# One slot of a gated-attention and token-mixing block in another order: keys-by-values in 128 columns ahead of the projections, one transfer more, linear attention behind the rotary product

## The chip, the cores and the metric

The kernel runs on one core of a Trainium2 chip. The metric is the device time of one execution in microseconds (us), the median of several runs. A profile of one execution shows every instruction with its engine, line, start and length. The engines are PE (TensorE matmuls; PEld its weight loads), DVE (VectorE), ACT (ScalarE), POOL (GpSimd) and SP (SyncE), which here only issues transfers; SPq and ACTq are the queues on which SP and ACT issue them.

## The reference, cut to what matters

The input is 16 sequences of 256 tokens with 128 features. Each token row is normalised, and two branches are added to the input: a gated attention with a quadratic part inside groups of 64 tokens and a linear part over the whole sequence, and a token-mixing feed-forward part.

```
x0 = layernorm(x)
# attention branch, xa = layernorm(x0) * ln1_w + ln1_b
qk   = silu(xa @ Wqk.T + bqk);  v = silu(xa @ Wv.T + bv);  gate = silu(xa @ Wg.T + bg)
quad_q, lin_q, quad_k, lin_k = rope(qk * gamma[i] + beta[i])      # 32 features each
quad = relu(quad_q @ quad_k.T / 64 + bias)**2 @ v                 # in groups of 64 tokens
lin  = lin_q @ (lin_k.T @ v / 256)                                # over the sequence of 256
attn = layernorm((gate * (quad + lin)) @ Wo.T + bo) * ln2_w + ln2_b
# feed-forward branch
xr, xk = mixes of x0 with the token before it (mu_r, mu_k)
ffn = sigmoid(xr @ W_r.T) * (relu(xk @ W_k.T)**2 @ W_v.T)
out = x + attn + ffn
```

## The kernel before, in words

The tokens are worked in 8 units of 512 (two sequences, 4 tiles of 128 tokens). Every engine has its own program, written out by hand in the order in which it runs; they meet only through semaphores. One pass of the loop over `u` is called a slot here. In slot u the kernel does the attention core of unit u and the projections of unit u+1, and it normalises the output of unit u-1. PE goes through a slot in this order: scores(u), transposes(u+1), mix_keys(u), receptance(u), project_qk(u+1), keys_by_values(u), quadratic(u), linear(u), rotary_heads(u+1), project_gate(u+1), mix_values(u), project_output(u), project_values(u+1).

The parts that the change touches are these.

- **keys_by_values(u)** (PE, L1020) multiplies the linear keys `lk` of 32 features by the values `v`, 256 columns at a time. Each sequence's result is computed twice, into two strips of 32 partitions of the bank `p_kv`, so that the sum lies at partitions 0 to 63 for one sequence and 64 to 127 for the other.
- **high_kv(u)** (ACT, L801) reads both strips of a sequence at once and writes their rounded copy into `kvs`, partitions 0 to 63; **low_kv(u)** (DVE, L540) writes the rounding error into partitions 64 to 95. Against it stand the linear queries `lqs` in three strips too: the rounded one (**high_queries**, inside move_heads, ACT, L736), the rest (**low_queries**, POOL, L342), and the rounded one again, copied by a transfer from ACT's queue (**copy_queries**).
- **linear(u)** (PE, L1037) adds `kvs` times `lqs` onto the quadratic part in `p_att`. **gate(u)** (DVE, L551) multiplies `p_att` by the gate into `gated`, in two halves of 512 columns, one for each half of the 256 features; project_output(u) (PE, L1058) needs both.
- **rotary_heads(u+1)** (PE, L966) writes the four heads of the next unit into the bank of `p_kv`, which low_kv(u) must have read; its input `Z` comes from silu_qk (ACT, L724) and rotary_inputs (POOL, L331).
- **rescale** (DVE, L509), **steps** (POOL, L324) and **mix** (DVE, L517 and L522) make the feed-forward inputs of unit u+1. **stats** and **variances** (DVE, from L433) take the statistics of a unit to come, **out_norm** (DVE, from L565) and **output** (DVE, L579) normalise unit u-1 and add the rest, **linear_keys** (DVE, L534) transposes the linear keys, **low_part** (DVE, L502) makes the low part of the projections' input, **flip_ratios** (DVE, L496) a small transposition for the ratios that SP sends through memory and back.
- SP issues, in a slot: the store of unit u-1, the four small stores and the spreading load of the ratios of unit u+2, and the load of unit u+4.

## Time and the profile before

| what | value |
|---|---|
| median of 3 runs | 126.53 us (126.26 to 127.02) |
| the profiled execution | 126.52 us, of which the span from the first to the last instruction is 124.7 us |
| PE busy | 116.5 us, 93% of the span |
| DVE, ACT, POOL busy | 97.9, 92.9, 83.7 us |

Busy time counts the length of instructions that may overlap; where an engine is held up shows in the chain of work that ended last, which goes back from the last instruction, at each step to what released it, or to the instruction ahead of it on its engine.

### The profile page before, as it was taken

The numbers are of one execution on the slowest core, as the hardware profiler recorded it, in microseconds if no ns is written. First come the engines' busy times: TensorE is split into PE (matmuls) and PEld (weight loads), VectorE is DVE, ScalarE is ACT, GpSimd is POOL, SyncE is SP. The second block draws the span as 40 slices with busy tenths as digits, with TensorE's granted clock in tenths as the row PEclk, the third lists the DMA queues.
The fourth block names the chain that finished last, engine by engine and source line by source line (L and its number), as shares of the span: only waits on it lengthen the run. The fifth ranks groups of instructions, "written<-read, shape, count | busy, mean of one in ns | idle before, by whom it ended". The sixth has DMA issues, their size and how long they took to land.

```text
span 124.7 us, 2947 instructions
## 1 busy us (share of the span) xinstructions
PE 116.5 (93%) x932; PEld 92.3 (74%) x932; DVE 97.9 (79%) x327; ACT 92.9 (74%) x193; POOL 83.7 (67%) x101
## 2 busy tenths in 40 slices
PE   6998949999999999999999999999999999999940
PEld 2465836799688977797689968897779768977930
DVE  0869699989967998879967996799884896587582
ACT  0647957699988798878889698879887883978140
POOL 5579358889793996489675969399648736566040
PEclk9999999999999999999999999999999999999999
DMA  3965330002330511124021502030113002101102
GB/s 105 294 121 160 116 105 8 0 21 58 113 92 1 143 47 33 56 74 118 0 84 30 165 0 87 6 105 3 50 39 80 25 0 84 26 0 34 50 0 87
DMA packets 12208, 8.18 MB, mean 66 GB/s; under 512 B 2081, under 2 KB 10786, under 8 KB 12194
## 3 DMA queue, kind: packets, MB, share of 16 engines
q1 hardware_dynamic: 10672, 6.80, 19.0%
q10 hardware_dynamic: 1522, 1.20, 3.9%
q8 instruction: 7, 0.11, 0.4%
q14 instruction: 7, 0.06, 0.1%
HBM read 5.36 MB, written 2.11 MB: 60 GB/s over the span
## 4 chain that ended last, share of the span: by engine, by line
PE 81%; DVE 2%; ACT 1%; issue 0%; DVEq 0%
PE ps L1028 13%; PE ps L1058 12%; PE ps L1020 6%; PE ps L999 6%; PE ps L1009 6%; PE ps L1047 5%; PE ps L966 5%; PE ps L941 4%; PE ps L939 4%; PE ps L938 4%; PE ps L991 3%; PE ps L1037 3%; PE ps L934 3%; PE ps L977 3%; PE ps L978 3%; PE ps L976 3%
## 5 line engine op out<-in xcount | busy, mean ns | idle before, releaser
L342 POOL TENSOR_TENSOR lqs<-qb,lqs 32x512 fp32r<-32x512 f32 x8 | 10.1, 1267 | 13.5 <-ACT lqs L736 11.9
L1028 PEld LDWEIGHTS ps<-a,v 128*128 128x128 f32 x128 | 14.9, 191 | 3.3 <-issue 3.3
L1028 PE MATMUL ps<-a,v 128*128 128x128 f32 x128 | 16.4, 281 | 0.0
L1058 PE MATMUL ps<-wo,gated 128*128 128x128 f32 x128 | 15.7, 276 | 0.1
L1058 PEld LDWEIGHTS ps<-wo,gated 128*128 128x128 f32 x128 | 14.9, 192 | 0.3 <-issue 0.3
L331 POOL TENSOR_TENSOR Z<-s,cst 64x512 f32<-64x512 f32 x7 | 8.8, 1264 | 7.7 <-ACT s L724 7.7
L551 DVE TENSOR_TENSOR gated<-ps,g 128x512 f32<-128x512 f32 x14 | 9.0, 686 | 6.0 <-PE ps L1037 6.0
L766 ACT ACTIVATE v<-ps 128x512 f32<-128x512 f32 x16 | 9.3, 592 | 5.2 <-PE ps L978 4.5
L294 POOL TENSOR_TENSOR rstd<-var,mhalf 128x8 f32<-128x8 f32 x7 | 12.0, 1717 | 1.6 <-DVE var L462 1.6
L938 PE MATMUL ps<-xhi,whi 128*128 128x512 f32 x24 | 12.9, 537 | 0.0
L1009 PEld LDWEIGHTS ps<-w,xr 128*128 128x128 f32 x64 | 8.4, 191 | 3.8 <-issue 3.7
L748 ACT ACTIVATE g<-ps,pbias 128x512 f32<-128x512 f32 x16 | 10.8, 675 | 0.5
L534 DVE STREAM_TRANSPOSE lk<-ps 32x128 f32<-32x128 f32 x32 | 10.2, 320 | 1.0
L351 POOL TENSOR_TENSOR xb<-X,row 128x512 f32<-128x512 f32 x8 | 10.3, 1281 | 0.0
L999 PE MATMUL ps<-xk,w 128*128 128x512 f32 x16 | 8.4, 604 | 1.7 <-DVE xk L517 1.7
L710 ACT ACTIVATE xa<-X,shift,rstd 128x128 f32<-128x128 f32 x24 | 9.8, 481 | 0.0
L976 PE MATMUL ps<-whi,xhi 128*128 128x256 f32 x32 | 9.6, 301 | 0.0
L324 POOL TENSOR_TENSOR step<-xnT 128x512 f32<-128x512 f32 x8 | 8.3, 1037 | 1.9 <-DVE xnT L489 1.9
L941 PE MATMUL ps<-xlo,whi 128*128 128x512 f32 x24 | 9.6, 399 | 0.0
L365 POOL TENSOR_TENSOR rest<-ffn,xb 128x512 f32<-128x512 f32 x7 | 9.0, 1282 | 0.8
L939 PE MATMUL ps<-xhi,wlo 128*128 128x512 f32 x24 | 9.4, 393 | 0.0
L732 ACT ACTIVATE kb<-ps 32x512 f32<-32x512 f32 x8 | 4.7, 591 | 6.2 <-PE ps L966 6.2
(108 smaller groups left out, 316.9 us busy)
## 6 DMA issues: line engine op xcount, KB each, us to landing
X<-in_x SPq DMA_DIRECT2D x7, 256.0 KB, 4.1
Q<-ratio_rows SPq DMA_DIRECT2D x7, 256.0 KB, 3.4
out_y<-Y SPq DMA_DIRECT2D x7, 256.0 KB, 2.2
lqs<-lqs ACTq DMA_DIRECT2D x8, 64.0 KB, 2.0
ratio_rows<-qT SPq DMA_DIRECT2D x28, 0.5 KB
w<-in_weights SPq DMA_DIRECT2D x1, 320.0 KB, 10.0
w<-in_weights SPq DMA_DIRECT2D x1, 288.0 KB, 3.7
row<-in_rows ACTq DMA_DIRECT2D x1, 192.0 KB, 5.8
```

Source lines behind the costliest of these rows:

```text
L294: pool.tensor_tensor(rstd[n % 2][:], var[n % 2][:], mhalf[:], ALU.pow).then_inc(rstd_ready, 1)
L351: pool.tensor_tensor(xb[:], X[u % NX][:], ln2b.unsqueeze(1).to_broadcast([P, NT, D]), ALU.add).then_inc(xb_ready, 1)
L534: dve.transpose(lk[q4 * BLOCK:(q4 + 1) * BLOCK, :, :], by_token[:, q4, :, :]).then_inc(lk_ready, 1)
L748: act.activation(g[n % 2][:, c, :], p_g[:, c, :], ACT.Silu, bias=pbias[:, c:c + 1]).then_inc(g_ready, 1)
L938: pe.matmul(dst, whi[:, at:at + P], xhi[:], start=True, stop=False)
L939: pe.matmul(dst, wlo[:, at:at + P], xhi[:], start=False, stop=False)
L941: return pe.matmul(dst, whi[:, at:at + P], xlo[:], start=False, stop=True)
L976: pe.matmul(dst, xhi[:, at], whi[:, wv], start=False, stop=False, skip_group_check=True)
L999: pe.matmul(p_k, w[:, W_K:W_K + D], xk[:].rearrange("p b n -> p (b n)"), start=True, stop=True).then_inc(k_done, 1)
L1009: last = pe.matmul(p_r[:, tile(t)], xr[:].rearrange("p b n -> p (b n)")[:, tile(t)], w[:, W_R:W_R + D], start=True, stop=True)
L1028: pe.matmul(p_att[:, c, tile(t)], v[:, t, c * P:(c + 1) * P], a2[:, t, :], start=(t == 0), stop=False, skip_group_check=True)
L1058: last = pe.matmul(bank[:, tile(t)], gated[:, c, tile(t)], wo[:, c, :], start=False, stop=(c == EC - 1), skip_group_check=True)
```

## The change

keys_by_values writes each product once, 128 columns at a time: the four strips of `p_kv` hold two sequences times two halves of the columns. high_kv and low_kv take one strip each, four instructions in place of two, of 32 partitions and 128 columns. The second strip of `kvs`, which high_kv wrote before, is now copied by a transfer from SP's queue (copy_kv), in the last slot by an ACT instruction; linear waits for it. PE does keys_by_values ahead of project_qk, project_gate right behind that, and rotary_heads ahead of linear. gate works by sequences, in four pieces of 256 columns, and project_output starts when the two pieces of the first sequence are there. On DVE mix(u+1) stands ahead of gate(u), and stats and variances of unit u+3 stand behind low_kv(u) (before: of unit u+2, ahead of out_norm(u-1)). On ACT high_kv stands ahead of silu_qk, silu_gate follows it, and the linear queries are written behind the value biases. On POOL low_queries, ratios, rstds and residuals take other places. Ahead of the loop, DVE does one linear-key transposition and the copy of the transposed input first, and three of the key transpositions after mix(0).

```diff
@@ sync
+            def copy_kv(u):
+                sp.wait_ge(kvh_ready, NB * EC * (u + 1))
+                sp.dma_start(kvs[QK:2 * QK, :, :].bitcast(F32), kvs[0:QK, :, :].bitcast(F32)
+                             ).then_inc(kv_copied, 16)
...
                 if u:
                     store(u - 1)
-                if u + 2 < units:
+                if u < final:
+                    copy_kv(u)
+                if u == 0:
+                    store_ratio(2)
+                    spread_ratio(2)
+                if u and u + 2 < units:
                     store_ratio(u + 2)
                     spread_ratio(u + 2)
@@ gpsimd
+            for u in range(1, units):
+                rstd3s(u - 1)
+                low_queries(u, rstd3_ready, u)
                 if u + 2 < units:
                     shifts(u + 2)
                     half_ratios(u + 2)
...
+                    ratios(u + 2)
+                squares(u)
+                if u + 1 < units:
                     rotary_inputs(u + 1)
                     steps(u + 1)
...
+                if u + 3 < units:
+                    rstds(u + 3)
...
+                residuals(u)
                 if u + 1 < units:
...
                     rests(u)
@@ vector
             def low_kv(u):
                 for b in range(NB):
...
+                    for c in range(EC):
+                        at = slice((EC * b + c) * QK, (EC * b + c + 1) * QK)
+                        wide = slice(c * P, (c + 1) * P)
+                        dve.wait_ge(kvh_ready, EC * (NB * u + b) + c + 1)
+                        dve.scalar_tensor_tensor(out=kvs[2 * QK:3 * QK, b, wide], in0=p_kv[at, 0:P],
...
             def gate(u):
...
+                dve.wait_ge(att_done, EC * (u + 1))
+                for b in range(NB):
+                    at = slice(b * SEQ, (b + 1) * SEQ)
+                    for c in range(EC):
+                        dve.tensor_tensor(gated[:, c, at], p_att[:, c, at], g[u % 2][:, c, at], ALU.mult
...
             normalize_mixed()
+            linear_keys(0, (0,))
+            transposed_mixed()
             flip_ratios(1)
             normalize(1)
-            transposed_mixed()
-            linear_keys(0, (0, 1, 2))
             mix(0)
...
                 else:
-                    if u + 2 < units:
-                        stats(u + 2)
-                        variances(u + 2)
                     out_norm(u - 1)
-                    linear_keys(u, (0, 1))
+                    linear_keys(u, (0, 1, 2, 3))
                     if u + 1 < units:
                         low_part(u + 1)
-                    linear_keys(u, (2, 3))
-                    if u + 1 < units:
                         rescale(u + 1)
                     output(u - 1)
                     low_kv(u)
+                    if u + 2 < units:
+                        flip_ratios(u + 2)
+                    if u + 3 < units:
+                        stats(u + 3)
+                        variances(u + 3)
                 if u + 1 < units:
+                    mix(u + 1)
                     gate(u)
...
                     feed_forward(u)
+                    if u == 0:
+                        stats(3)
+                        variances(3)
@@ scalar
                 for b in range(NB):
-                    act.activation(kvs[0:2 * QK, b, :], p_kv[2 * b * QK:2 * (b + 1) * QK, 0:E],
-                                   ACT.Identity, scale=1.0 / SEQ).then_inc(kvh_ready, 1)
+                    for c in range(EC):
+                        at = slice((EC * b + c) * QK, (EC * b + c + 1) * QK)
+                        act.activation(kvs[0:QK, b, c * P:(c + 1) * P], p_kv[at, 0:P], ACT.Identity,
+                                       scale=1.0 / SEQ).then_inc(kvh_ready, 1)
...
                 keys_relu(u)
-                sigmoid(u)
+                high_kv(u)
                 if u + 1 < units:
                     silu_qk(u + 1)
-                high_kv(u)
+                    silu_gate(u + 1)
+                sigmoid(u)
@@ tensor
                 for t in range(2):
                     for b in range(NB):
-                        for r in (2 * b, 2 * b + 1):
-                            last = pe.matmul(p_kv[r * QK:(r + 1) * QK, 0:E], lk[:, 2 * b + t, :],
-                                             v[:, 2 * b + t, :], start=(t == 0), stop=(t == 1))
+                        for c in range(EC):
+                            last = pe.matmul(p_kv[(EC * b + c) * QK:(EC * b + c + 1) * QK, 0:P],
+                                             lk[:, 2 * b + t, :], v[:, 2 * b + t, c * P:(c + 1) * P],
+                                             start=(t == 0), stop=(t == 1))
...
                 receptance(u)
+                keys_by_values(u)
                 if u + 1 < units:
                     project_qk(u + 1)
-                keys_by_values(u)
+                    project_gate(u + 1)
                 quadratic(u)
-                linear(u)
                 if u + 1 < units:
                     rotary_heads(u + 1)
-                    project_gate(u + 1)
+                linear(u)
                 mix_values(u)
```

On PE, in the middle of slot 1 before, receptance is followed by the three rows of project_qk, keys_by_values (`ps<-v,lk`), quadratic (`ps<-a2,v`), linear (`ps<-lqs,kvs`) and rotary_heads (`ps<-Z,heads`); project_gate and mix_values come next.

```order
L1009 MATMUL ps<-w,xr 128x128 x4
L938 MATMUL ps<-xhi,whi 128x512
L939 MATMUL ps<-xhi,wlo 128x512
L941 MATMUL ps<-xlo,whi 128x512
L1020 MATMUL ps<-v,lk 32x256 x8
L1028 MATMUL ps<-a2,v 128x128 x8
L1037 MATMUL ps<-lqs,kvs 128x256 x4
L966 MATMUL ps<-Z,heads 128x512
```

In the changed kernel the same stretch ends, behind the last row of project_gate, so:

```order
L963 MATMUL ps<-xlo,whi 128x512
L1052 MATMUL ps<-a2,v 128x128 x8
L988 MATMUL ps<-Z,heads 128x512
L1065 MATMUL ps<-lqs,kvs 128x256 x4
L1075 MATMUL ps<-wf,kact 128x128 x4
L1088 MATMUL ps<-wo,gated 128x128 x8
```

What moved: keys_by_values (now L1043, 32x128) and the nine rows of the two projections stand ahead of quadratic, and between linear and project_output (`ps<-wo,gated`) only mix_values (`ps<-wf,kact`) is left; before, rotary_heads and project_gate stood there as well.

On DVE, in a slot before, low_kv (`kvs<-ps,kvs`) is followed by gate, flip_ratios, mix (xk, xr), feed_forward and the statistics of the next unit, which end where out_norm (`st2<-ps`) begins.

```order
L540 SCALAR_TENSOR_TENSOR kvs<-ps,kvs 32x256 x2
L551 TENSOR_TENSOR gated<-ps,g1 128x512 x2
L496 STREAM_TRANSPOSE qT1<-q 128x32
L517 SCALAR_TENSOR_TENSOR xk<-step,vec,xnT 128x512
L522 SCALAR_TENSOR_TENSOR xr<-step,vec,xnT 128x512
L559 SCALAR_TENSOR_TENSOR ffn<-rt,ps 128x512
L433 BN_STATS st<-X0 128x6 x4
L454 BN_AGGR mv0<-st 128x2 x4
L460 TENSOR_SCALAR var0<-mv0 128x4
L462 TENSOR_SCALAR var0<-mv0 128x4
L467 TENSOR_SCALAR minus0<-mv0 128x4
L565 BN_STATS st2<-ps 128x6 x4
```

In the changed kernel, from low_kv on:

```order
L558 SCALAR_TENSOR_TENSOR kvs<-ps,kvs 32x128 x4
L511 STREAM_TRANSPOSE qT0<-q 128x32
L448 BN_STATS st<-X1 128x6 x4
L469 BN_AGGR mv1<-st 128x2 x4
L475 TENSOR_SCALAR var1<-mv1 128x4
L477 TENSOR_SCALAR var1<-mv1 128x4
L482 TENSOR_SCALAR minus1<-mv1 128x4
L532 SCALAR_TENSOR_TENSOR xk<-step,vec,xnT 128x512
L537 SCALAR_TENSOR_TENSOR xr<-step,vec,xnT 128x512
L570 TENSOR_TENSOR gated<-ps,g0 128x256 x4
L578 SCALAR_TENSOR_TENSOR ffn<-rt,ps 128x512
L584 BN_STATS st2<-ps 128x6 x4
```

What moved: flip_ratios, the statistics and mix stand between low_kv and gate, and behind feed_forward out_norm follows at once.

On SP, in a slot of the changed kernel, the copy of `kvs` stands behind the store of the output and ahead of the ratios; before there was no such row.

```order
L246 DMA out_y<-Y0 128x4x128
L241 DMA kvs<-kvs 32x512
L229 DMA ratio_rows<-qT1 4x32 x4
L235 DMA Q1<-ratio_rows 128x512
L220 DMA X1<-in_x 128x4x128
```

What moved: one issue more, behind the store, so every row below it is issued that much later.

## Rows read from the trace of the kernel before

**Rows 1.** The profile page: busy time of the engines.

```profile
PE 116.5 (93%) x932; PEld 92.3 (74%) x932; DVE 97.9 (79%) x327; ACT 92.9 (74%) x193; POOL 83.7 (67%) x101
```

**Rows 2.** The chain that ended last: start, length, what. Slots 0, 1, 4.

```profile
26.71 1.79 PE ps L1058 x16
...
40.29 1.79 PE ps L1058 x16
...
59.91 0.23 PE ps L938
...
60.61 1.00 PE ps L1020 x16
61.61 1.98 PE ps L1028 x16
63.59 0.48 PE ps L1037 x4
...
66.31 0.89 PE ps L1047 x8
67.20 1.79 PE ps L1058 x16
...
70.41 0.61 PE ps L991 x16
...
73.36 0.23 PE ps L938
```

**Rows 3.** The same chain in the last slot.

```profile
116.31 0.49 PE ps L1037 x4
116.93 0.77 DVE gated L677 x2
...
117.83 2.04 PE ps L1058 x16
```

**Rows 4.** Timeline of ACT, then POOL, slot 4: start, length, instruction.

```profile
60.67 0.68 ACT L724 ACTIVATE s<-ps,pbias 64x512 f32<-64x512 f32 x1
61.68 0.78 ACT L801 ACTIVATE kvs<-ps 64x256 fp32r<-64x256 f32 x2 [0.33 <-PE ps L1020]
...
61.43 1.26 POOL L331 TENSOR_TENSOR Z<-s,cst 64x512 f32<-64x512 f32 x1 [1.07 <-ACT s L724]
62.66 1.04 POOL L324 TENSOR_TENSOR step<-xnT 128x512 f32<-128x512 f32 x1
```

**Rows 5.** Timeline of DVE, end of slot 4 and slot 5.

```profile
67.95 0.86 DVE L433 BATCH_NORM_STATS2 st<-X 128x6 f32<-128x128 f32 x4
...
69.53 0.88 DVE L565 BATCH_NORM_STATS2 st<-ps 128x6 f32<-128x128 f32 x4
...
74.40 1.12 DVE L579 SCALAR_TENSOR_TENSOR Y<-ps,rstd,rest 128x128 f32<-128x128 f32 x4
75.55 0.87 DVE L540 SCALAR_TENSOR_TENSOR kvs<-ps,kvs 32x256 fp32r<-32x256 f32 x2
```

**Rows 6.** DMA issues: count, size of each, median us to landing.

```profile
out_y<-Y SPq DMA_DIRECT2D x7, 256.0 KB, 2.2
lqs<-lqs ACTq DMA_DIRECT2D x8, 64.0 KB, 2.0
```

**Rows 7.** Timeline of DVE, from ahead of the loop into slot 0.

```profile
13.38 0.21 DVE L496 STREAM_TRANSPOSE qT<-q 128x32 f32<-128x32 f32 x1 [1.09 <-POOL q L317]
...
14.51 0.69 DVE L489 COPY xnT<-ps 128x512 f32<-128x512 f32 x1
15.23 1.02 DVE L534 STREAM_TRANSPOSE lk<-ps 32x128 f32<-32x128 f32 x3
16.35 0.75 DVE L517 SCALAR_TENSOR_TENSOR xk<-step,vec,xnT 128x512 f32<-128x512 f32 x1
17.02 0.75 DVE L522 SCALAR_TENSOR_TENSOR xr<-step,vec,xnT 128x512 f32<-128x512 f32 x1
...
20.33 0.69 DVE L509 TENSOR_TENSOR xnT<-ps,Q 128x512 f32<-128x512 f32 x1
```

More of the change, by code:

```diff
@@ L397, in _ @@
             steps(1)
-            for u in range(units):
-                if u + 2 < units:
-                    rstds(u + 2)
-                if u:
-                    rstd3s(u - 1)
-                    residuals(u)
+            rstds(2)
+            shifts(2)
+            half_ratios(2)
+            ratios(2)
+            rests(0)
+            rstds(3)
+            for u in range(1, units):
+                rstd3s(u - 1)
+                low_queries(u, rstd3_ready, u)
                 if u + 2 < units:
@@ L407, in _ @@
                     half_ratios(u + 2)
[L408 removed]
+                    ratios(u + 2)
+                squares(u)
+                if u + 1 < units:
                     rotary_inputs(u + 1)
                     steps(u + 1)
[L411 to L414 removed]
+                if u + 3 < units:
+                    rstds(u + 3)
+                else:
+                    pool.wait_ge(mix_ready, 2 * min(u + 2, units))
+                residuals(u)
                 if u + 1 < units:
[L416 to L419 removed]
                     rests(u)
@@ L660, in _ @@
                     low_kv(u)
+                    if u + 2 < units:
[3 more added lines that the diff above has]
+                        variances(u + 3)
                 if u + 1 < units:
+                    mix(u + 1)
                     gate(u)
-                    if u and u + 2 < units:
-                        flip_ratios(u + 2)
-                    mix(u + 1)
                     if u == 0:
@@ L668, in _ @@
                     feed_forward(u)
+                    if u == 0:
+                        stats(3)
+                        variances(3)
             u = final
-            dve.wait_ge(g_ready, EC * (u + 1))
-            dve.wait_ge(o_done, u)
-            dve.wait_ge(att_done, EC * (u + 1))
-            for b in range(NB):
-                at = slice(b * SEQ, (b + 1) * SEQ)
-                for c in range(EC):
-                    dve.tensor_tensor(gated[:, c, at], p_att[:, c, at], g[u % 2][:, c, at], ALU.mult
-                                      ).then_inc(gated_ready, 1)
+            gate(u)
             feed_forward(u)
@@ L850, in _ @@
             move_heads(0)
+            high_queries(0)
             for u in range(units):
@@ L1033, in linear @@
                 pe.wait_ge(lq_copied, 16 * (u + 1))
-                pe.wait_ge(kv_ready, NB * (u + 1))
+                pe.wait_ge(kv_ready, NB * EC * (u + 1))
+                if u < final:
+                    pe.wait_ge(kv_copied, 16 * (u + 1))
+                else:
+                    pe.wait_ge(last_kv_copied, 1)
                 for c in range(EC):
@@ L1052, in project_output @@
                 share = NT // len(banks)
-                for h, bank in enumerate(banks):
-                    pe.wait_ge(obias_ready, u + h + 1)
-                    pe.wait_ge(gated_ready, EC * (u + 1 + h))
-                    for t in range(h * share, (h + 1) * share):
-                        for c in range(EC):
-                            last = pe.matmul(bank[:, tile(t)], gated[:, c, tile(t)], wo[:, c, :],
-                                             start=False, stop=(c == EC - 1), skip_group_check=True)
-                    last.then_inc(o_done, 1)
+                for t in range(NT):
+                    h = t // share
+                    if t % share == 0:
+                        pe.wait_ge(obias_ready, u + h + 1)
+                    if t % HT == 0:
+                        pe.wait_ge(gated_ready, EC * (NB * u + t // HT + 1))
+                    for c in range(EC):
+                        last = pe.matmul(banks[h][:, tile(t)], gated[:, c, tile(t)], wo[:, c, :],
+                                         start=False, stop=(c == EC - 1), skip_group_check=True)
+                    if t % share == share - 1:
+                        last.then_inc(o_done, 1)
             warm_up()
```

43 lines of the change are left out of this document (16 added, 27 removed).

## The prediction

> **What bounds the kernel now.** I read the page first: PE is busy for 93% of the span, no other engine for more than 79% [rows 1]. Busy time says little by itself, so I went to the chain that ended last. From slot 0 to the last slot it is PE's own work without a gap: keys_by_values ends where quadratic starts (60.61 + 1.00 = 61.61), quadratic where linear starts, and project_qk of slot 4 stands at 59.91, that of slot 5 at 73.36 [rows 2]. A slot costs 13.45 us, all of it matmuls. So whatever is taken off PE in a slot is worth its full time, until something else in the slot becomes longer than PE's round. The profiled execution took 126.52 us, the median of the runs is 126.53, so the sum can be made against either.
>
> **keys_by_values in 128 columns.** 16 records take 1.00 us now [rows 2]. The records of project_output have 128 columns and take 1.79/16 = 0.112 each when they run one behind the other. 16 of twice the width would take 3.6 in that way, so the four strips run side by side, in four rounds: 4 x 0.224 = 0.90, and 0.10 ahead of the first. With 128 columns: 4 x 0.112 + 0.10 = 0.55. The low bound is half, 0.50; the high bound 0.74, on a straight line between these 16 records of 256 columns and the 16 of scores with 64, which take 0.61. I take 0.57, a saving of 0.43 us in each slot.
>
> **PE's round after the change.** Between linear and project_output rotary_heads and project_gate stood before: linear ended at 63.59 + 0.48 = 64.07 and the output began at 67.20, so gate had 3.13 us of cover. Now only mix_values (0.89) is there. The last slot already gates by sequences with nothing else in between: linear ends at 116.80, the first two pieces run from 116.93 for 0.77, the output starts at 117.83, 1.03 us after linear [rows 3]. So 0.89 becomes 1.03 and PE's round is 13.45 - 0.43 - 0.89 + 1.03 = 13.16 us, if DVE is free at once when linear ends.
>
> **The round through ACT, POOL and DVE.** DVE now does mix(u+1) ahead of gate(u), so gate waits for whatever mix waits for. I follow it from the start of gate(u-1). First the output starts 0.90 later [rows 3]; then come the output 1.79 and the values (68.99 to 70.41) 1.42; from scores to the end of receptance 70.41 to 73.36, 2.95; keys_by_values 0.57 [rows 2]: 7.63 to its end. Then high_kv, which now stands ahead of silu_qk: it starts 0.07 after the product, and was two instructions of 0.39 each, the second starting only when the first was over [rows 4]. Four of half the width cost between 0.78 (all by columns) and 1.56 (nothing by columns). I take the middle, 1.17, for a piece that is part fixed and part columns. Then `s` 0.68, 0.08 to POOL (60.67 + 0.68 to 61.43), `Z` 1.23 until `step` starts, `step` 1.04 [rows 4], 0.03 to DVE, mix 1.42 (16.35 to 17.02 + 0.75) [rows 7]. The sum is 7.63 + 0.07 + 1.17 + 0.68 + 0.08 + 1.23 + 1.04 + 0.03 + 1.42 = 13.35, from which I take some 0.05 because `s` starts as the last piece of high_kv ends its pass: 13.3 us. With the bounds of high_kv it is 12.9 to 13.7. This is longer than PE's 13.16 and sets the slot: it gives back a third of what keys_by_values saves.
>
> The Trainium skill prices the pieces of high_kv otherwise: "VectorE: DVE Perf Modes", section on the TRN2 errata, gives ScalarE from PSUM 172 cycles plus one per element at 1.2 GHz, which is an estimate of 0.25 us for 128 columns, and for 256 0.36 where the row has 0.39. By it four pieces are 1.0, this round 13.13, and PE's 13.16 would set the slot, 0.7 us less in all.
>
> **DVE's own round.** From the start of gate: 0.90 + 1.79 to the end of the output and 0.04 more; from out_norm to low_kv 69.53 to 75.55, 6.02 us without a gap [rows 5]; low_kv; flip_ratios 0.2 [rows 7]; the statistics 67.95 to 69.53, 1.58; mix 1.42. low_kv was 0.87 for two; four pieces cost 0.87 to 1.74. The four 128-column pieces of output, on the same kind of instruction, take 1.12 or 0.28 each [rows 5]; without overlap some 0.31, so 1.24. The round is 2.73 + 6.02 + 1.24 + 0.2 + 1.58 + 1.42 = 13.2 (12.8 to 13.7). It lies just below the others: it is hidden, and with dear pieces it is not. Gating in quarters lengthens gate by about 0.15 in all, but behind gate and feed_forward DVE waits for the end of the output anyway.
>
> **The copy of kvs.** SP issues it behind the store of unit u-1, which waits for output(u-1). Both are ready about 1.2 us after keys_by_values ends; a store takes 2.2 to land, the 64 KB copy of the queries 2.0 [rows 6]. The copy lands between 1.2 + 2.0 = 3.2 after keys_by_values (as if alone) and 1.2 + 2.2 + 2.0 = 5.4 (only after the store has landed). I take 3.7, nearer to the first, since both are on their way together and most of either's time is the same for 64 and 256 KB. linear comes 0.70 + 4.70 - 0.48 = 4.92 after it (project_qk 59.91 to 60.61; quadratic, rotary_heads and project_gate from 61.61 to 66.31 without linear's 0.48) [rows 2]. So the cover is 1.2 us. Behind the copy SP issues the ratios and the load; DVE needs the ratios only in the next slot. At the far end linear would be 0.5 late.
>
> **Slots 0 and 1.** Ahead of the loop the copy into `xnT` waited behind flip_ratios and four normalisations (13.38 to 14.51, after a wait of 1.09 for `q`) [rows 7]. Now it comes ahead of them, at about 13.0; `step` is ready at 14.85 and mix(0) starts about 14.9 in place of 16.35. PE gains 1.45 there. But the three transpositions (1.02) now stand behind low_part, ahead of keys_by_values, and ahead of rescale(1): from the end of mix(0), 17.77, to rescale at 20.33 there were 2.56 us of DVE work; now it is 2.56 + 0.70 from 16.3, so rescale ends at 20.25. project_gate(1) waits for it, now ahead of quadratic: from 20.4 it is 4.70 to the end of linear, 25.1, and the output starts at 26.1 where it started at 26.71 [rows 2]. 0.6 is left. Then DVE, after gate(0) from 25.2 (two times 0.77 less the overlap, 1.35), flip 0.2, feed_forward 0.6 (instructions of this width take 0.69, and overlap a little) and the statistics of unit 3 (1.58), comes to out_norm(0) at 28.95, a microsecond after the output ended. Its own chain, 6.02 + 1.24 + 0.2 + 1.58 + 1.42, puts gate(1) at 39.4 and the output of slot 1 at 40.3, as before (40.29). So the first two slots gain nothing: what is won ahead of the loop is lost on DVE.
>
> **The last slot.** keys_by_values saves 0.43; the four pieces of high_kv and the ACT copy of the strip (about 0.55, an estimate between the 0.39 of 256 columns and the 0.68 of `s` with 512 [rows 4]) must fit under quadratic (1.98), 0.07 + 1.17 + 0.05 + 0.55 = 1.84, and nearly do. I count 0.38.
>
> **Sum.** Slots 2 to 6 give 5 x (13.45 - 13.3) = 0.75, the last 0.38, the first two 0: 126.5 - 1.13 = 125.4 us.
>
> **The rivals.**
>
> 1. The pieces are cheap and PE's round of 13.16 sets the slots, and the 0.6 of slot 0 survives because DVE's chain in slot 1 is shorter than I count. That gives 0.6 + 5 x 0.29 + 0.43 = 2.5: 124.0 us. For it speaks that I took the middle for high_kv; against it that the two pieces of high_kv did not overlap and that DVE's 6.02 us have no gap.
> 2. The loop's gain is eaten whole: a round of 13.45 by some 0.15 more on the way from high_kv to mix, or a copy that lands 0.2 to 0.5 late. Only the last slot gains: 126.1 to 126.5 us. For it speaks that three rounds lie within 0.2 of each other.
> 3. Slower: DVE becomes the bound. Its place is low_kv: if a piece of 128 columns costs what one of 256 does, 0.435, four take 1.74 and DVE's round is 13.7. Then slot 1 loses 0.5, slots 2 to 4, which have the statistics, 0.25 each: with the last slot's 0.38 that is 126.5 + 1.25 - 0.38 = 127.4. It decides from about 0.40 us a piece on. Against it stand the 0.28 of output's pieces. The Trainium skill has this as a rule: "TensorEngine Tiling (Array Packing)", section PSUM Bottleneck, says that tiling speeds up TensorE but not the emptying of PSUM. Here there are twice the instructions to empty the bank, and by that rule PE's 0.43 would be no gain at all; the trace of before, where PE never waits in the loop, can't show it.
>
> **How the numbers follow.** The forecast has a chance of 0.50 and a range of its own of 124.9 to 125.9; rival 1 0.20, rival 2 0.18, rival 3 0.12. The range of 8 in 10 goes from 124.2 to 127.0, which leaves out the far end of rivals 1 and 3. About 0.5% (0.63 us) is what a measurement of this kernel can tell from no change: faster than 125.9 are rival 1 and four fifths of the forecast, 0.60; the rest of the forecast and most of rival 2 lie within, 0.25; slower are rival 3 and a bad case of rival 2, 0.15.
>
> **What would show it.** In the changed profile: keys_by_values at about 0.57 for 16 records; high_kv at about 1.17 for four; gate waiting for DVE's own mix and not for linear, and PE with a gap of 0.2 to 0.3 ahead of project_output in each slot; a distance of about 13.3 between equal places of slots 2 to 6; mix(0) at about 14.9 and PE waiting for rescale(1) near 20; out_norm(0) about 1 us after its output. The prediction is wrong if linear waits for the copy, if low_kv takes more than 1.5, or if the slots come out at 13.45 or more.

## The result and the profile after

The changed kernel is slower: 128.70 us median of 4 runs (128.19 to 128.94) beside 126.78 (126.26 to 127.08) for the kernel before on the same chip, a ratio of 1.013 with an interval of 1.009 to 1.018. The forecast was 125.4 us, with a range of 124.2 to 127.0 and a chance of 0.15 for slower. The profiled execution took 128.94 us with a span of 126.9. Here and below a median is of all executions, while a ratio leaves out the few that fell into a slower state of the chip (four of twelve in the last run on the start, one or none elsewhere).

The page shows PE busy for less time than in [rows 1], and the three other engines for more:

```profile
PE 115.8 (91%) x932; PEld 93.7 (74%) x932; DVE 103.1 (81%) x357; ACT 96.4 (76%) x210; POOL 86.2 (68%) x101
...
L1088 PE MATMUL ps<-wo,gated 128*128 128x128 f32 x128 | 16.2, 280 | 2.5 <-DVE gated L570 2.3
...
L816 ACT ACTIVATE kvs<-ps 32x128 fp32r<-32x128 f32 x32 | 8.6, 269 | 4.5 <-PE ps L1043 3.9
...
L558 DVE SCALAR_TENSOR_TENSOR kvs<-ps,kvs 32x128 fp32r<-32x128 f32 x32 | 9.2, 288 | 1.2 <-ACT kvs L816 0.2
...
kvs<-kvs SPq DMA_DIRECT2D x7, 64.0 KB, 2.0
```

PE, which waited for nobody in the loop, now waits 2.3 us for `gated` over the kernel. The timeline of PE from one output product to the next shows where: 0.4 us ahead of each output, and nowhere else in this slot.

```profile
54.31 2.02 PE L1088 MATMUL ps<-wo,gated 128*128 128x128 f32 x16 [0.38 <-DVE gated L570]
...
57.69 0.69 PE L1013 MATMUL ps<-qb,kb 128*64 128x64 f32 x16
...
60.65 0.65 PE L1043 MATMUL ps<-v,lk 128*32 128x128 f32 x16
61.22 0.50 PE L960 MATMUL ps<-xhi,whi 128*128 128x512 f32 x1
...
63.42 1.95 PE L1052 MATMUL ps<-a,v 128*128 128x128 f32 x16
65.20 1.02 PE L988 MATMUL ps<-Z,heads 128*128 128x512 f32 x2
65.66 1.04 PE L1065 MATMUL ps<-lqs,kvs 96*128 96x256 f32 x4
66.54 1.05 PE L1075 MATMUL ps<-wf,kact 128*128 128x128 f32 x8
67.99 0.80 PE L1088 MATMUL ps<-wo,gated 128*128 128x128 f32 x5 [0.39 <-DVE gated L570]
```

The timelines of the other engines in the same slot are the round that the prediction followed: ACT, POOL, DVE, and SP's queue.

```profile
61.36 1.15 ACT L816 ACTIVATE kvs<-ps 32x128 fp32r<-32x128 f32 x4 [0.40 <-PE ps L1043]
62.53 0.68 ACT L737 ACTIVATE s<-ps,pbias 64x512 f32<-64x512 f32 x1
...
63.30 1.27 POOL L343 TENSOR_TENSOR Z<-s,cst 64x512 f32<-64x512 f32 x1 [1.22 <-ACT s L737]
64.54 1.03 POOL L336 TENSOR_TENSOR step<-xnT 128x512 f32<-128x512 f32 x1
65.75 2.14 POOL L306 TENSOR_TENSOR rstd<-var,mhalf 128x8 f32<-128x8 f32 x1 [0.18 <-DVE var L477]
...
53.41 1.42 DVE L570 TENSOR_TENSOR gated<-ps,g 128x256 f32<-128x256 f32 x4
...
63.69 0.83 DVE L448 BATCH_NORM_STATS2 st<-X 128x6 f32<-128x128 f32 x4
...
64.97 0.63 DVE L475 TENSOR_SCALAR var<-mv 128x4 f32<-128x4 f32 x1
...
65.65 0.74 DVE L532 SCALAR_TENSOR_TENSOR xk<-step,vec,xnT 128x512 f32<-128x512 f32 x1
66.31 0.74 DVE L537 SCALAR_TENSOR_TENSOR xr<-step,vec,xnT 128x512 f32<-128x512 f32 x1
67.08 1.42 DVE L570 TENSOR_TENSOR gated<-ps,g 128x256 f32<-128x256 f32 x4
...
62.71 0.51 SPq L241 DMA_DIRECT2D kvs<-kvs  x1
```

`step` ends at 65.57 and mix starts at 65.65; gate starts behind mix at 67.08, 1.42 after the start of linear (65.66). In the run with gate ahead of mix, below, where gate waits for linear alone, it starts 1.18 after it. So gate is 0.24 late for the sake of mix.

**Where PE's slot goes.** In the timeline of PE I took the distance from the first product of each stage to that of the next, so a wait counts with the stage ahead of it. The stretch is the same in all: from one output product to the next, in the kernel before the one that ends with the output for which [rows 2] have 67.20 (67.04 in the timeline); each column names its start. The last five columns are experiments below.

| stage | before 53.59 | after 54.31 | order alone 53.83 | narrow alone 55.20 | narrow, early 54.65 | ACT's copy 54.50 | residual early 53.55 |
|---|---|---|---|---|---|---|---|
| output | 1.71 | 1.78 | 1.78 | 1.71 | 2.18 | 1.85 | 1.89 |
| values to mix_keys | 3.56 | 3.57 | 3.57 | 3.57 | 3.59 | 3.59 | 3.57 |
| receptance | 0.81 | 0.98 | 0.98 | 0.81 | 1.02 | 1.44 | 0.98 |
| keys_by_values | 1.00 | 0.58 | 1.00 | 0.57 | 0.57 | 0.57 | 0.57 |
| qk and gate | 2.67 | 2.20 | 2.20 | 2.68 | 2.60 | 2.21 | 2.20 |
| quadratic | 1.81 | 1.78 | 1.78 | 2.49 | 1.98 | 1.70 | 1.70 |
| linear and rotary | 1.02 | 1.34 | 1.34 | 1.01 | 1.22 | 1.41 | 1.41 |
| mix_values | 0.89 | 1.44 | 1.20 | 0.89 | 0.89 | 0.89 | 0.89 |
| slot | 13.45 | 13.67 | 13.85 | 13.72 | 14.06 | 13.66 | 13.22 |

keys_by_values gives its 0.43. qk and gate in one run give 0.47 more: in the kernel before, the first product behind rotary_heads is followed 0.64 later by the second (64.36, 65.00), and the second by the third after 0.23.

```profile
64.36 0.79 PE L938 MATMUL ps<-xhi,whi 128*128 128x512 f32 x1
65.00 0.39 PE L939 MATMUL ps<-xhi,wlo 128*128 128x512 f32 x1
```

Receptance and linear with rotary take back 0.17 and 0.32, where the next stage is now one of another kind of product. PE's own work in the slot is thus 13.67 - 0.55 = 13.12. But mix_values takes 1.44 to the output in place of 0.89, which is 0.55 of waiting, and the slot is 0.22 longer.

### The profile page after: what moved, and what is told of

The parts are those of the page before. It is cut to its first block and busy times, and to the rows that moved or that the text cites. A ratio compares the mean times of both kernels' runs of the same rounds, so it can differ in the third digit from the quotient of the medians.

```text
span 126.9 us, 3011 instructions
## 1 busy us (share of the span) xinstructions
PE 115.8 (91%) x932; PEld 93.7 (74%) x932; DVE 103.1 (81%) x357; ACT 96.4 (76%) x210; POOL 86.2 (68%) x101
## 5 line engine op out<-in xcount | busy, mean ns | idle before, releaser
L1088 PEld LDWEIGHTS ps<-wo,gated 128*128 128x128 f32 x128 | 14.9, 191 | 3.8 <-issue 3.8
L1052 PE MATMUL ps<-a,v 128*128 128x128 f32 x128 | 15.7, 276 | 0.0
L306 POOL TENSOR_TENSOR rstd<-var,mhalf 128x8 f32<-128x8 f32 x7 | 14.4, 2057 | 1.4 <-DVE var L477 1.4
L570 DVE TENSOR_TENSOR gated<-ps,g 128x256 f32<-128x256 f32 x32 | 11.3, 417 | 1.7 <-PE ps L1065 1.5
L816 ACT ACTIVATE kvs<-ps 32x128 fp32r<-32x128 f32 x32 | 8.6, 269 | 4.5 <-PE ps L1043 3.9
L384 POOL TENSOR_TENSOR rstd<-var,mhalf 128x4 f32<-128x4 f32 x7 | 7.1, 1019 | 6.8 <-DVE var L591 6.8
L584 DVE BATCH_NORM_STATS2 st<-ps 128x6 f32<-128x128 f32 x28 | 6.2, 285 | 5.7 <-PE ps L1088 5.7
L960 PE MATMUL ps<-xhi,whi 128*128 128x512 f32 x24 | 10.4, 432 | 0.2 <-DVE xnT L524 0.2
L763 ACT ACTIVATE g<-ps,pbias 128x512 f32<-128x512 f32 x16 | 10.1, 674 | 0.2 <-PE ps L963 0.2
L558 DVE SCALAR_TENSOR_TENSOR kvs<-ps,kvs 32x128 fp32r<-32x128 f32 x32 | 9.2, 288 | 1.2 <-ACT kvs L816 0.2
L770 ACT ACTIVATE ps<-row 128x512 f32<-128x512 f32 x16 | 9.0, 593 | 1.4 <-DVE gated L570 1.1
```

Of the source, the lines that this page charges most:

```text
L306: pool.tensor_tensor(rstd[n % 2][:], var[n % 2][:], mhalf[:], ALU.pow).then_inc(rstd_ready, 1)
L570: dve.tensor_tensor(gated[:, c, at], p_att[:, c, at], g[u % 2][:, c, at], ALU.mult).then_inc(gated_ready, 1)
L763: act.activation(g[n % 2][:, c, :], p_g[:, c, :], ACT.Silu, bias=pbias[:, c:c + 1]).then_inc(g_ready, 1)
L960: pe.matmul(dst, whi[:, at:at + P], xhi[:], start=True, stop=False)
L1052: pe.matmul(p_att[:, c, tile(t)], v[:, t, c * P:(c + 1) * P], a2[:, t, :], start=(t == 0), stop=False, skip_group_check=True)
L1088: last = pe.matmul(banks[h][:, tile(t)], gated[:, c, tile(t)], wo[:, c, :], start=False, stop=(c == EC - 1), skip_group_check=True)
```

## The experiments

Each result gives the median and its ratio to the kernel before on the same chip.

**The order alone.** The change with the wide keys_by_values, high_kv and low_kv of before, and no copy.

```diff
-                        for c in range(EC):
-                            last = pe.matmul(p_kv[(EC * b + c) * QK:(EC * b + c + 1) * QK, 0:P],
+                        for r in (2 * b, 2 * b + 1):
+                            last = pe.matmul(p_kv[r * QK:(r + 1) * QK, 0:E], lk[:, 2 * b + t, :],
...
-                if u < final:
-                    copy_kv(u)
```

> The changed kernel with the keys_by_values, high_kv and low_kv of before (256 columns, each product written twice, two pieces) and no copy of the strip at all; the new order of PE, ACT, DVE and POOL stays. Theory A: the order is what costs. keys_by_values is 0.43 longer, high_kv 0.4 shorter, so the round through ACT stays near 13.7, while PE's round with its wait for gate becomes 13.8: 13.7 to 13.85 a slot, median 129.3 to 130.3. Rival B (the transfer and the four pieces cost the time): without them the median falls to 126.5 to 127.5.

128.82 us, 1.014 (1.010 to 1.018); every slot 13.85. The order by itself costs 0.40 a slot; the narrow products give back 0.18 of their 0.43, for mix_values then waits 1.44 and not 1.20. The loop is as expected; the median is half a microsecond or more under that, on which see the next section.

**The narrow products alone**, in the order of before, with the strip copied by ACT.

```diff
+                act.wait_ge(kvh_ready, NB * EC * (u + 1))
+                act.activation(kvs[QK:2 * QK, :, :], kvs[0:QK, :, :].bitcast(F32), ACT.Identity
+                               ).then_inc(kv_copied, 1)
```

> The kernel before with only keys_by_values in 128 columns, high_kv and low_kv in four pieces, and the second strip of kvs copied by an ACT instruction in every slot; all orders as before, no transfer more. Theory A: PE is the bound there and the pieces fit under quadratic, so nearly the whole 0.43 of each of 8 slots is gained: slots of 13.0 to 13.1, median 123.2 to 124.2. Rival C (twice the instructions to empty the bank cost on ACT and DVE what PE saves): linear waits for them, slots at 13.4 or more, median 126 or more.

128.54 us, 1.010 (1.007 to 1.013); slots of 13.70 in the middle: rival C. Theory A falls. PE, ACT and DVE at the place, from three timelines:

```profile
65.22 0.71 PE L1048 MATMUL ps<-lqs,kvs 96*128 96x256 f32 x4 [0.44 <-DVE kvs L544]
...
62.88 1.15 ACT L806 ACTIVATE kvs<-ps 32x128 fp32r<-32x128 f32 x4
64.05 0.63 ACT L809 ACTIVATE kvs<-kvs 32x512 fp32r<-32x512 f32 x1
...
62.58 1.12 DVE L582 SCALAR_TENSOR_TENSOR Y<-ps,rstd,rest 128x128 f32<-128x128 f32 x4
63.73 1.24 DVE L544 SCALAR_TENSOR_TENSOR kvs<-ps,kvs 32x128 fp32r<-32x128 f32 x4
```

The bank is emptied by twice the instructions (1.15 and 1.24 where two wide ones took 0.78 and 0.87 [rows 4, 5]), and DVE's, which linear waits for, start only behind `output` (62.58 + 1.12). Quadratic, which now begins 0.43 earlier, no longer covers them: 2.49 in place of 1.81 to linear. This agrees with the rule of "TensorEngine Tiling (Array Packing)" in the Trainium skill, section PSUM Bottleneck, that the prediction gave to rival 3. In the order of before, then, the narrow products gain nothing.

**Narrow products, early, in the rest of the order of before.**

```diff
+                keys_by_values(u)
                 if u + 1 < units:
                     project_qk(u + 1)
-                keys_by_values(u)
...
-                sigmoid(u)
+                high_kv(u)
                 if u + 1 < units:
                     silu_qk(u + 1)
-                high_kv(u)
+                high_kv_copy(u)
+                sigmoid(u)
```

> The order of before with the narrow keys-by-values, as in the run of the narrow products alone, but keys-by-values stands ahead of the next sequence's qk product on TensorE; on ScalarE the four pieces come first, then the silu of qk, then the strip's copy (by ScalarE, no transfer), then the sigmoid; on VectorE all linear keys come ahead of the low part of the next transposes, and the low pieces ahead of the output. Theory A (the narrow products do save about 0.4 us on TensorE, and the run of them alone lost it because the bank was emptied too late for linear): in that run linear waited 0.44 us for pieces that began 0.1 us behind keys-by-values and ended behind the output; here keys-by-values ends about 0.85 us earlier and the pieces, the copy and the low pieces end about 0.3 us before linear's turn. The slot falls to 13.0 to 13.1 us, the wait of linear to under 0.1, and the median to 123.5 to 124.6 (before on the same chip about 126.8). Rival B (TensorE's round has no such slack, another wait takes its place: rotary for Z, or the gate): slots of 13.4 to 13.7 and a median of 126.3 to 128.5.

130.33 us, 1.028 (1.023 to 1.034); slots of 14.01 to 14.06, longer than even rival B had it. Theory A falls again, though of the 0.68 lost at quadratic 0.51 comes back. In the timelines of PE and ACT the values wait for their biases, which ACT, with 0.63 more of copying in its slot, writes late, and linear still starts 0.14 behind the end of that copy (64.64). The table has 0.47 more at the output and 0.17 at quadratic.

```profile
56.82 0.39 PE L985 MATMUL ps<-whi,xhi 128*128 128x256 f32 x1 [0.23 <-ACT ps L758]
...
64.78 0.71 PE L1049 MATMUL ps<-lqs,kvs 96*128 96x256 f32 x4
...
64.01 0.63 ACT L809 ACTIVATE kvs<-kvs 32x512 fp32r<-32x512 f32 x1
```

**Two more instructions on ACT**, in the changed kernel between high_kv and silu_qk.

```diff
                 high_kv(u)
                 if u + 1 < units:
+                    for i in range(2):
+                        act.activation(spare[:, 2 * u + i, :], ident, ACT.Identity)
                     silu_qk(u + 1)
```

> The changed kernel with two more instructions of 128x128 on ScalarE in each slot between the pieces of kvs and the silu of qk (they write a tile that nobody reads). Theory A (the round of the changed kernel runs through ScalarE's pieces, the silu, Z, step, mix and the gate, and nothing in it has slack): each slot grows by what the two take, 0.5 to 0.6 us, to 14.2 to 14.3, and the median by seven times that, to 132.2 to 133.0. Rival B (VectorE's or TensorE's own work sets the slot, and the chain has some slack): the slots grow by under 0.2 us and the median stays under 130.

131.26 us, 1.034 (1.027 to 1.042). In the timelines of ACT and PE the two take 0.52 (63.82 to 64.34); the slot grew by 0.48, from 13.67 to 14.15, and the wait for `gated` from 0.39 to 0.77. Theory A stands in its kind, though slot and median lie a little below its figures (14.2 to 14.3, 132.2 to 133.0): the round through high_kv, silu, Z, step, mix and gate sets the slot, with almost no slack.

```profile
63.82 0.51 ACT L887 ACTIVATE spare<-cst 128x128 f32<-128x128 f32 x2
64.34 0.68 ACT L738 ACTIVATE s<-ps,pbias 64x512 f32<-64x512 f32 x1
...
69.75 0.46 PE L1093 MATMUL ps<-wo,gated 128*128 128x128 f32 x2 [0.77 <-DVE gated L571]
```

**Gate ahead of mix** on DVE, in the changed kernel.

```diff
+                    gate(u)
                     mix(u + 1)
-                    gate(u)
```

> The changed kernel with one edit: on DVE gate(u) stands ahead of mix(u+1) again. Theory A (the slot is set by the round gate, output, values, keys_by_values, high_kv, silu_qk, rotary_inputs, steps, mix, gate, 13.66 us): gate now waits for linear alone, which ends about 0.3 us earlier than gate starts now; the slots come to about 13.4, PE's own round with one wait per slot for gate and the full latency of the first product behind that wait; the median falls by 7 x 0.26 = 1.8 to about 126.9. Rival B (the transfer for kvs and the new neighbours on DVE and POOL cost the time, not the order of mix and gate): the slots stay at 13.6 to 13.7, the median at 128.3 to 129.

130.31 us, 1.026 (1.023 to 1.029). The slots of the middle are 13.50 to 13.56, between the two theories, and the median is above both: the first slot took 15.03, the last but one 13.90, the last 11.20. mix_values takes 1.20 to the output, not 1.44, so the wait for mix is gone. But mix comes late behind gate, and the linear keys behind that: receptance, at the end of which PE waits for them, takes 1.06 to 1.11 in the middle and 2.28 in the first slot, not 0.98. In the middle slots the first half of mix also takes 1.15 to 1.20 and not 0.74, while POOL adds the residual, which the runs below take up. The rows are from the timelines of PE and DVE and from the groups of PE between 24 and 45 us (busy time, mean ns, idle time ahead):

```profile
66.29 1.04 PE L1065 MATMUL ps<-lqs,kvs 96*128 96x256 f32 x4
...
67.47 1.42 DVE L570 TENSOR_TENSOR gated<-ps,g 128x256 f32<-128x256 f32 x4 [0.95 <-PE ps L1065]
...
L1043 PE MATMUL ps<-v,lk 128*32 128x128 f32 x16 | 0.6, 277 | 1.2 <-DVE lk L549 1.2
```

**Gate ahead of mix, and rotary behind linear.** The same, and

```diff
                 quadratic(u)
+                linear(u)
                 if u + 1 < units:
                     rotary_heads(u + 1)
-                linear(u)
```

> The changed kernel with two edits: gate(u) ahead of mix(u+1) on DVE, and on PE linear(u) ahead of rotary_heads(u+1) again, so that rotary_heads and mix_values both lie between linear and project_output. Theory A: PE has 1.75 us of cover for the 1.03 that gate needs, waits no more, and runs its own sum of 13.45 - 0.43 = 13.0 a slot; median 123.8 to 124.6. Rival B (transfer and neighbours): linear, now 0.86 earlier, waits for the copy of kvs, slots at 13.4 or more, median 126.5 or more.

128.20 us, 1.008 (1.006 to 1.011): rival B. Behind the first slot (14.17) they take 13.66 to 13.77, one 13.05, one 13.34. Rotary now covers the gate, and the copy is uncovered; the timelines of PE, ACT and SP's queue show that SP issues it behind the store, and late. It isn't the only wait: keys_by_values waits for the linear keys four times, 1.4 us in all, and the first half of mix takes up to 1.86.

```profile
65.93 0.71 PE L1065 MATMUL ps<-lqs,kvs 96*128 96x256 f32 x4 [0.49 <-DMA kvs<-kvs]
...
61.43 1.16 ACT L816 ACTIVATE kvs<-ps 32x128 fp32r<-32x128 f32 x4 [0.39 <-PE ps L1043]
...
63.35 1.00 SPq L241 DMA_DIRECT2D kvs<-kvs  x1
```

**ACT issues the copy.** The same, and

```diff
+                if u < final:
+                    act.dma_start(kvs[QK:2 * QK, :, :].bitcast(F32), kvs[0:QK, :, :].bitcast(F32)
+                                  ).then_inc(kv_copied, 16)
```

> The run with gate first and rotary behind linear, with one more edit: ScalarE issues the copy of kvs itself, right behind its four pieces, in place of SP behind the store. In that run linear waited 0.5 us for the copy in most slots, whose issue began 0.75 us behind the last piece and took 1.0; the one slot in which it came in time took 13.05. Theory A (the late copy is what keeps those slots at 13.7): the copy lands about 2.0 after the pieces, some 0.5 before linear's turn; slots of 13.05 to 13.3, linear waits under 0.1, the median 125.0 to 126.4. Rival B (VectorE's own work, gate, a mix stretched beside POOL and the chain from the output statistics to the linear keys, takes the copy's place): keys-by-values waits for the linear keys, slots of 13.4 to 13.7, median 127.0 to 128.3.

127.53 us, 1.006 (1.003 to 1.010). Linear no longer waits in the slot of the table, but it is 13.66 still: rival B. The slots behind the first are 13.67, 13.66, 13.86, 13.46 and 13.22, so two are outside its 13.4 to 13.7. The timelines of PE, DVE and POOL show keys_by_values waiting for the linear keys; in DVE's mix ahead of them one half took 1.77 us while POOL added the residual.

```profile
61.38 0.65 PE L1038 MATMUL ps<-v,lk 128*32 128x128 f32 x16 [0.39 <-DVE lk L541]
...
55.43 1.77 DVE L529 SCALAR_TENSOR_TENSOR xr<-step,vec,xnT 128x512 f32<-128x512 f32 x1
...
55.02 1.64 POOL L355 TENSOR_TENSOR xb<-X,row 128x512 f32<-128x512 f32 x1
```

**The residual early on POOL.** The same, and

```diff
                 squares(u)
+                residuals(u)
                 if u + 1 < units:
                     rotary_inputs(u + 1)
                     steps(u + 1)
...
-                residuals(u)
```

> The run with ScalarE's own copy, with one more edit: POOL adds the residual (X and row into xb) ahead of Z and step, where it was idle, and not behind the power of the next statistics, where it ran beside VectorE's mix. In that run the second instruction of mix took 1.77 us in place of 0.74 whenever that addition ran, and keys-by-values waited 0.4 for the linear keys, which VectorE made too late. Theory A (the addition on POOL holds VectorE up, and that is what keeps those slots at 13.66): mix takes 1.42 again, keys-by-values doesn't wait, slots 2 to 6 take 13.05 to 13.25, the first slot stays near 14.2; median 124.8 to 126.0, 0.6 to 1.5% faster than the kernel before. Rival B (POOL's addition only moves the stretch, to the low pieces, the output or the statistics, or makes Z and step later): slots of 13.4 to 13.7 and a median of 126.8 to 127.8.

125.72 us (125.41 to 126.06), 0.991 (0.987 to 0.994): faster than both kernels. Mix takes 1.42 again, keys_by_values doesn't wait, and the slots behind the first are 13.22 to 13.24, as theory A has them. The timelines of PE, DVE and POOL:

```profile
60.00 0.65 PE L1036 MATMUL ps<-v,lk 128*32 128x128 f32 x16
...
54.40 0.75 DVE L527 SCALAR_TENSOR_TENSOR xr<-step,vec,xnT 128x512 f32<-128x512 f32 x1
...
64.55 1.01 DVE L472 TENSOR_SCALAR minus<-mv 128x4 f32<-128x4 f32 x1
...
61.39 1.30 POOL L355 TENSOR_TENSOR xb<-X,row 128x512 f32<-128x512 f32 x1
...
64.50 1.03 POOL L328 TENSOR_TENSOR step<-xnT 128x512 f32<-128x512 f32 x1
```

**The variances behind mix**, to free gate of the 1.01 us instruction above.

```diff
                         stats(u + 3)
-                        variances(u + 3)
                 if u + 1 < units:
                     gate(u)
                     mix(u + 1)
+                    if u and u + 3 < units:
+                        variances(u + 3)
```

> The run with the residual on POOL put early, with one more edit: VectorE takes the three small instructions that make the variances of a later unit behind mix and not ahead of gate. In that run the last two of them stood beside POOL's step, one took 1.01 us in place of 0.16, and gate began 0.2 to 0.3 late: slots of 13.22. Theory A (any of VectorE's instructions that reads and writes SBUF alone is held while POOL adds or multiplies, and moving these away frees gate): gate follows linear at once, slots 2 to 4 take 13.05, the median is 0.3 to 0.7 us under 125.7. Rival B (the three only fall beside another POOL instruction, or make the linear keys late): slots of 13.2 or more and a median of 125.6 or more.

127.98 us, 1.007 (1.004 to 1.010): rival B. Gate does follow linear, as theory A has it, but the slots with that edit are 13.78 to 14.11. POOL's power for that unit comes later and pushes `rest` behind it; in the timelines of DVE, POOL and PE `rest` now stands beside another small instruction of DVE, ahead of the linear keys. Nor was gate what made the output stage long: in two of these slots it still takes 1.85 and not 1.71, and there ACT ends the first half of the value biases at 56.83 (56.25 + 0.58), and the values start at 56.89. In the run with the residual early it is 55.38 and 55.44; so what its 13.22 has above 13.05 probably lies there, which no run tested.

```profile
58.79 1.09 DVE L581 TENSOR_SCALAR var<-mv 128x4 f32<-128x4 f32 x1
...
58.58 1.28 POOL L369 TENSOR_TENSOR rest<-ffn,xb 128x512 f32<-128x512 f32 x1
...
62.04 0.64 PE L1037 MATMUL ps<-v,lk 128*32 128x128 f32 x16 [0.51 <-DVE lk L539]
```

**The start.** Three runs changed it. DVE's order of before ahead of the loop, in the changed kernel:

> The changed kernel with VectorE's order ahead of the loop as it was before (flip of ratios and normalizing first, three linear keys ahead of the mix, one behind). Theory A (the new start gains little, because normalizing now runs beside a POOL instruction and is stretched): the first output product starts within 0.3 us of the changed kernel's 26.83, and the median within 0.4 of its 128.7. Rival B (the new start gains the 1.4 us that the prediction gave it at the mix, and something else loses it): the first output product starts 0.8 us or more later, and the median is 129.5 or more.

128.66 us, 1.016 (1.010 to 1.021), the median of the changed kernel. The first output product starts at 26.38, 0.45 earlier, which neither theory has; scores(0) itself began 0.99 earlier. From the first product of scores(0) to the first output product it takes 12.56, the changed kernel 12.02 (14.81 to 26.83), the kernel before 12.26 (14.29 to 26.55). So in the profiles the new start gains 0.54 up to the first output, of which the medians show nothing.

The same edit in the run with ACT's copy:

> The same, and VectorE's order ahead of the loop as before the change. In the changed kernel that edit alone brought the first output product 0.45 us forward. Theory A (the start is independent of the slots): the first output product at 26.1 to 26.3, slots as in the run beside it, the median 0.2 to 0.5 us under that run's. Rival B (what is won ahead of the loop is lost in the first slot, where VectorE is behind anyway): the output products of slot 1 and later start within 0.15 us of that run's.

128.41 us, 1.014 (1.007 to 1.021): 0.9 above its neighbour in the median, though the intervals overlap. The first output product came 0.58 later, the second 0.31: neither theory.

In the run with the residual early, feed_forward ahead of the flip of the ratios in the first slot:

> The same, and in the first slot VectorE does feed_forward ahead of the flip of the ratios, for which it waited 0.37 us. Theory A (VectorE's chain from the first gate to the linear keys of unit 1 sets the first slot): the wait for the ratios goes, the first slot is 0.2 to 0.4 shorter, the median 0.2 to 0.4 under the run beside it. Rival B (POOL's rest and power wait for the same ratios and the statistics come no earlier): no difference beyond 0.15.

126.53 us, 0.992 (0.988 to 0.997): no gain, and neither theory. The first slot is 15.03 in place of 14.29; the ratios come later, DVE's rescale waits 1.15 for them, and the qk and gate products take 3.40 and not 2.20.

## Why the prediction was wrong

**Where the loop stands.** In the profiles the time from scores(0) to the last output product is 103.54 before (14.29 to 117.83) and 104.49 after (14.81 to 119.30): 0.95 longer, where 1.13 shorter was forecast. It is made of -0.24 ahead of the first output, +0.24 in the first slot, +1.03 in the next five (68.30 in place of 67.27) and -0.08 in the last. Of the 2.08 between forecast and result the five slots make 1.78 and the last 0.30. The prediction's own sign of being wrong, slots of 13.45 or more, came.

**The two rounds.** The prediction had PE's own work at 13.45 - 0.43 = 13.02 and, with 0.14 more for the gate behind linear, PE's round at 13.16. The work is 13.12, so with the same 0.14 the round would be 13.26: 0.10 was missing there, and the gain at the projections and the loss at the changes of stage were not in the sum. It had the right bound, the round through ACT, POOL and DVE, at 13.3, and the run with two more instructions on ACT confirms that this round sets the slot. Its size is the step that failed: 13.67. From gate to gate (53.41 to 67.08): 0.90 to the output as forecast; from there to scores 3.38 (54.31 to 57.69), where 1.79 + 1.42 = 3.21 was put; to keys_by_values 2.96, put 2.95; to high_kv 0.71, put 0.57 + 0.07; the four pieces 1.17, as put; `s` and the hand-over 0.77, put 0.76; Z 1.24, put 1.23; step to mix 1.11, put 1.07; mix 1.43, put 1.42. The 0.05 taken off for an overlap wasn't there. Half of the missing 0.37 is the first term. The 1.79 came from the chain, which counts an instruction from the end of the one before it (67.20; the timeline has the start at 67.04). From start to start it was 3.29 before (53.59 to 56.88), and behind a wait it is 0.09 more; the last slot's row, with 2.04 for an output that starts behind a wait, pointed to it [rows 3]. The rest are hand-overs of some hundredths each.

**The sign.** 13.3 and 13.45 were 0.15 apart, a sum of some ten terms. The forecast gave 0.18 to a gain eaten whole and 0.12 to slower by another mechanism, low_kv on DVE. These pieces took 0.31 and not 0.40, so rival 3 was not what happened; a round past 13.45 by the path already followed was not among the cases. Rival 2 is nearest: "some 0.15 more on the way from high_kv to mix" would have to read 0.37 on the whole round.

**high_kv.** 1.17 was taken, the middle between bounds, and four pieces take 1.15, which start 0.29 apart. The estimate of 1.0 from "VectorE: DVE Perf Modes" in the Trainium skill, TRN2 errata, is too low by 0.15.

**DVE's own round** was put at 13.2. In the timeline it is as late as `step`: the last of the statistics starts at 65.58, mix at 65.65. But in the two slots without statistics the distance is 13.64, so they cost 0.03 and don't set the slot.

**The copy** landed in time, as put, but for the slot behind the first output: there SP's issue took 1.21 and not 0.51, the copy landed at 38.43, and linear starts at 38.56, 0.84 behind rotary and not 0.46. Its cover was there only because rotary stood ahead of linear; without that it was the wait.

**The start.** The copy into `xnT` came early, at 13.51, and mix(0) at 16.09, not 14.9. The four normalisations on DVE took 1.93 (from 14.24), 1.08 in the kernel before, and POOL's `step` (14.28 to 15.32) ran beside them; the forecast had put nothing for that. About 0.5 of either delay is the later start of the whole loop (14.81 in place of 14.29). With that taken off, out_norm(0) at 29.50 came as put, 28.95. The first two slots together gained nothing, as put.

**The last slot** saved 0.08, put 0.38: keys_by_values gives 0.43, and 0.28 of it goes into quadratic (2.09 in place of 1.81), behind which linear waits for the strip that ACT copies until 117.41.

**What stays open.** Of the 2.18 by which the spans differ, 1.23 lie outside the loop: scores(0) 0.52 later, and 0.71 more behind the last output product (7.61 in place of 6.90). The 0.52 is no more than the scatter between runs: eight experiments share the changed kernel's program up to the loop, and their scores(0) starts between 14.14 and 15.10. The 0.71 is all in the last store. DVE's last instruction starts 4.1 behind the start of the last output in both; the last store is issued 4.59 behind it in place of 4.48 and lands at 7.16 in place of 6.45. In the six runs that have the new order without SP's copy it lands at 6.07 or 6.08, in the five with it (the changed kernel among them) at 6.45 to 7.16. That may point to SP's queue, but the two runs that copy with an ACT instruction, in the order of before, have 6.72 and 6.89, and no run tested it. So of the 1.9 us in the medians about half is the loop's, shown; the other half is located, not explained, and medians that lie within a microsecond of each other, as the order alone and the changed kernel, don't rank two loops. The distances in the profiles do.

## What to carry to other kernels

When a narrower product saves an engine time, follow what empties its result: here four instructions in place of two took 1.15 and 1.24 us in place of 0.78 and 0.87, and the moves that gave them cover took it from gate. When two rounds lie within two tenths of each other, sum the longer one from rows taken behind a wait, not from rows of an engine that never waits. And each edit that takes one wait away here showed the next: only the fourth in a chain of edits (gate first, rotary behind linear, ACT's copy, residual early) made the kernel faster.

## What the runs showed of the hardware

Some instructions of DVE stand still while POOL adds or multiplies. `xr`, which reads two tiles in SBUF, took 1.77 in place of 0.74 beside POOL's `xb`, and moving `xb` away gave the 0.74 back. Of the instructions with one tile in SBUF, `var` took 0.63 and 1.09 in place of 0.17 beside `step` and `rest`, `minus` 1.01 in place of 0.16 beside `step`, and the small ones end with the POOL instruction (64.97 + 0.63 = 65.60, `step` at 65.57). But not all that DVE reads from SBUF is held: four of the statistics `st<-X` took 0.83 beside `Z` (63.69; `Z` runs from 63.30 to 64.57), and in all runs one of them takes 0.25 to 0.30, whatever POOL does. So the "any" in theory A of the run with the variances behind mix does not hold. Those that read a PSUM bank and one tile (`gated`, `ffn`) kept their lengths. It goes the other way too: `rstd` on POOL took 2.14 beside mix in the changed kernel, 1.64 in the one with ACT's copy. In the kernel before every instruction of mix took 0.71 to 0.75. "SBUF — State Buffer" in the Trainium skill, section Who interferes with whom, has this as a port pair that DVE and POOL share, which DVE needs for a second input in SBUF or in its two-port modes, and which the first to come keeps for a whole instruction. The rows agree for `xr` beside `xb`, and for `st<-X`, which has one input; in which mode `var` and `minus` ran no row shows. Beside the power (`rstd`) `xr` was not held (66.31, 0.74), which the rule as it stands would not lead one to expect.
